# Latent attention prepared inside the selected-token loop: three batches, roots by batch, splits on ScalarE and Pool

**Trace summary.** How to read it: one execution, slowest core, us unless ns; L and a number is a source line. 1 busy time by engine, 2 the same in 40 slices (tenths; PEclk the granted TensorE clock), 3 DMA queues, 4 the chain that set the end, 5 groups by cost and what they waited for, 6 DMA issues and landing times.

```text
span 941.1 us, 26344 instructions
## 1 busy us (share of the span) xinstructions
PE 801.6 (85%) x10856; PEld 568.7 (60%) x10856; DVE 603.0 (64%) x1778; ACT 375.3 (40%) x897; POOL 121.7 (13%) x259
## 2 busy tenths in 40 slices
PE   3579999975649999998994799999958999999996
PEld 2456766664535777777773355556535677777775
DVE  5856777575754677685765466667543667776664
ACT  2432232221514444443341156666723544443442
POOL 5110000000100010000002533441000001000000
PEclk9978989696979999999996589999979999999998
DMA  5000000000000000000000433223000000000000
GB/s 206 1 2 2 2 2 3 1 3 1 1 0 2 2 3 2 3 3 2 2 1 8 129 83 85 70 83 90 2 0 2 2 3 3 2 3 2 12 13 23
DMA packets 13781, 20.28 MB, mean 22 GB/s; under 512 B 1504, under 2 KB 12128, under 8 KB 12256
## 3 DMA queue, kind: packets, MB, share of 16 engines
q1 hardware_dynamic: 13520, 18.41, 6.7%
q10 hardware_dynamic: 144, 0.20, 0.1%
HBM read 14.28 MB, written 4.19 MB: 20 GB/s over the span
## 4 chain that ended last, share of the span: by engine, by line
PE 67%; DVE 15%; issue 9%; ACT 6%; POOL 2%; DMA 1%; DVEq 0%; SPq 0%; POOLq 0%; ACTq 0%
PE bank L1563 7%; PE bank L1625 7%; PE bank L1594 4%; PE bank L1616 3%; PE bank L1570 3%; PE bank L1651 3%; PE bank L1042 3%; PE bank L633 2%; PE bank L1063 2%; PE bank L1076 2%; PE bank L1813 2%; PE bank L1610 2%; PE bank L1766 2%; PE bank L1752 2%; PE bank L1760 1%
## 5 line engine op out<-in xcount | busy, mean ns | idle before, releaser
L1357 DVE TENSOR_REDUCE arena<-bank 128x2 f32<-128x512 f32 x128 | 85.1, 688 | 53.5 <-PE bank L1042 52.9
L1180 ACT ACTIVATE arena<-bank 128x512 f32<-128x512 f32 x128 | 74.5, 593 | 51.2 <-PE bank L1063 50.4
L1563 PE MATMUL bank<-arena,w_sb 128*128 128x256 f32 x256 | 74.7, 417 | 1.3 <-ACT arena L1887 1.3
L1908 ACT ACTIVATE arena<-bank 128x768 f32<-128x768 f32 x64 | 51.8, 810 | 44.2 <-PE bank L1616 44.2
L2117 DVE TENSOR_REDUCE arena<-bank 128x4 f32<-128x768 f32 x64 | 60.8, 950 | 10.7 <-PE bank L1594 10.6
L1563 PEld LDWEIGHTS bank<-arena,w_sb 128*128 128x128 f32 x256 | 45.7, 198 | 19.2 <-issue 12.8
L1625 PE MATMUL bank<-arena 128*32 128x192 f32 (+2 forms) x1536 | 54.4, 274 | 1.2 <-DVE x L2132 1.2
L2109 DVE TENSOR_SCALAR arena<-bank 128x512 f32<-128x512 f32 x32 | 22.1, 692 | 51.8 <-PE bank L1563 51.8
L1625 PEld LDWEIGHTS bank<-arena 128*32 128x32 f32 x1536 | 42.3, 109 | 18.9 <-issue 13.5
L1042 PE MATMUL bank<-arena 72*128 72x256 bf16 x256 | 52.6, 293 | 1.1 <-DVE arena L1357 1.1
L1594 PE MATMUL bank<-arena 64*64 64x128 f32 (+1 forms) x1024 | 46.3, 297 | 8.0 <-DVE arena L2117 6.3
(11 more groups left out here) (280 smaller groups left out, 1757.9 us busy)
## 6 DMA issues: line engine op xcount, KB each, us to landing
arena<-q_dram SPq DMA_DIRECT2D x24, 192.0 KB
arena<-k_dram SPq DMA_DIRECT2D x24, 192.0 KB
w_sb<-w_dram SPq DMA_DIRECT2D x2, 1514.5 KB, 10.8
q_dram<-arena SPq DMA_DIRECT2D x24, 64.0 KB, 2.8
k_dram<-arena SPq DMA_DIRECT2D x24, 64.0 KB, 2.0
x<-x_dram SPq DMA_DIRECT2D x4, 256.0 KB, 4.6
out_dram<-x SPq DMA_DIRECT2D x4, 256.0 KB, 2.3
arena<-arena SPq DMA_DIRECT2D x32, 4.0 KB
```

The lines of the kernel that those rows point to most:

```text
L1180: act.activation(a_pT[:, u % (2 * GROUP), :, :].rearrange("p k t -> p (k t)"), bank[2 + u % 2][:, :], ACT.Exp).then_inc(S["p"], 1)
L1357: dve.tensor_reduce(a_mx[:, i % 2, :, u % GROUP], bank[s % 2][:, :].rearrange("p (h k) -> p h k", h=HALVES), AX_X, ALU.max, negate=True).t ...
L1563: ins = pe.matmul(to[:, j * T:(j + 1) * T], w_sb[:, at:at + P], g_zT[b % 2][:], start=True, stop=True)
```

**Starting point.**

| what | value |
|---|---|
| median of 3 runs | 945.3 us (944.01 to 949.57) |
| profiled execution | 942.98 us, span 941.1 us |
| PE busy | 801.6 us (85%) |
| DVE busy | 603.0 us (64%) |
| ACT busy | 375.3 us (40%) |
| POOL busy | 121.7 us (13%) |
| chain that ended last | PE 67%, DVE 15%, issue 9%, ACT 6%, POOL 2%, DMA 1% |

**Task.**

```python
x = x + 0.5 * _L1_ffn_ref(_layernorm(x), ...)
x = x + _L1_attn_ref(_layernorm(x), ...)

def _layernorm(x, eps=1e-05):
    return (x - mean(x)) / sqrt(var(x) + eps)

def _L1_attn_ref(x, Wq, bq, Wl, bl, Wk, bk, Wv, bv, Wo, bo):   # 16 heads of 8
    q = (x @ Wq + bq).reshape(B, S, H, Dh)
    latent = x @ Wl + bl                                       # 32 wide
    k = (latent @ Wk + bk).reshape(B, S, H, Dh)
    v = (latent @ Wv + bv).reshape(B, S, H, Dh)
    attn = softmax(einsum('bihd,bjhd->bhij', q, k) * Dh ** -0.5)
    out = einsum('bhij,bjhd->bihd', attn, v).reshape(B, S, D)
    return out @ Wo + bo
```

**Change tried.** The preparation of the latent batches 0, 1 and 2 (EARLY = 3) moves from the latent stage into passes 2 to 7 of R1's token loop. Batch n has its root at pass 2 + n (`early_root`, and Ln and Exp in `early_scalar`), its normalisation and turn at pass 3 + n, its query and latent projection at 4 + n, its keys and values at 5 + n. The root is taken for two tiles at a time for these batches; the root of the last ten tiles is started at the beginning of the latent stage and finished (`rest_of_root`) after the seventh maximum. The latent loop starts at b = -1 and prepares batches 3 to 7 at b = 0 to 4, as before.

The split changes for all batches: ScalarE writes the high part (`high_q`, and the second copy in `copy_keys`), and POOL does three steps: subtraction, rounding, subtraction straight to the third part. POOL also splits batch 0. POOL's fills of `a_v` start after R1's first batch. SP issues all spills and loads of batches 0 to 2 ahead of its loop. The memory of the latent stage is laid out from another offset.

```diff
+        EARLY_TURN, EARLY_Q, EARLY_KV = ({3 + n: n for n in range(EARLY)}, {4 + n: n for n in range(EARLY)},
+                                         {5 + n: n for n in range(EARLY)})
+        EARLY_ROOT = {2 + n: n for n in range(EARLY)}
+        def high_q(act, S, n):
+            act.wait_ge(S["q"], n + 1)
+            wait(act, S["spilled_q"], 48 * n)
+            act.activation(a_parts[0][:, 0, :], a_q[:], ACT.Copy).then_inc(S["high"], 1)
+        def copy_keys(act, S, n, frm):
+            wait(act, S["split"], 2 * SPLIT * n)
+            act.activation(a_kf[:], frm[:, 0:T], ACT.Copy).then_inc(S["kv"], 1)
+            wait(act, S["spilled_k"], 48 * n)
+            act.activation(a_parts[1][:, 0, :], frm[:, 0:T], ACT.Copy).then_inc(S["high"], 1)
+        def early_tensor(pe, S, at):
+            if at in EARLY_KV:
+                n = EARLY_KV[at]
+                pe.wait_ge(S["kv"], 3 * n + 1)
+                pe.wait_ge(S["q"], n + 1)
...
+            if at in EARLY_Q:
+                pe.wait_ge(S["yT"], EARLY_Q[at] + 1)
...
+        def early_scalar(act, S, at):
+            if at in EARLY_KV:
+                n = EARLY_KV[at]
+                high_q(act, S, n)
+                act.wait_ge(S["kv_psum"], n + 1)
+                copy_keys(act, S, n, bank[5])
...
+            if at in EARLY_Q:
...
+            if at in EARLY_ROOT:
+                inv_sqrt_scalar(act, S["roots_before"] + n + 1, 1, tiles_of(n))
+        def early_q(dve, S, at):
+            if at in EARLY_Q:
+                n = EARLY_Q[at]
+                dve.wait_ge(S["kv"], 3 * n + 1)
+                wait(dve, S["split"], 2 * SPLIT * (n - 1) + SPLIT)
+                dve.tensor_scalar(a_q[:], bank[6][:, 0:T], w("a_bq"), SCALE_A, ALU.add, ALU.mult).then_inc(S["q"], 1)
         def latent_tensor(pe, S, prev):
-            pe.wait_ge(*prev)
-            pe.wait_ge(S["begin"], norm_links(0) + 1)
...
-            turn_y(0)
-            project_q(0)
-            project_kv(0)
-            for b in range(1 - PREP, B + 1):
-                ahead, now, behind = b + PREP < B, 0 <= b < B, b >= 1
+            for b in range(-1, B + 1):
+                ahead, now, behind = EARLY <= b + PREP < B, 0 <= b < B, b >= 1
...
             def copy_kv(n):
+                high_q(act, S, n)
                 act.wait_ge(S["kv_psum"], n + 1)
-                wait(act, S["split"], 2 * SPLIT * n)
-                act.activation(a_kf[:], bank[7][:, 0:T], ACT.Copy).then_inc(S["kv"], 1)
+                copy_keys(act, S, n, bank[7])
                 wait(act, S["o_psum"], 2 * NGROUPS * (n - PREP))
...
         def split(eng, S, n, j):
+            eng.wait_ge(S["high"], 2 * n + j + 1)
             wait(eng, S["split"], at)
-            rounded(eng, part[:, 0, :], src[:]).then_inc(S["split"], 1)
+            eng.tensor_tensor(a_rest[:], src[:], part[:, 0, :], ALU.subtract).then_inc(S["split"], 1)
             eng.wait_ge(S["split"], at + 1)
-            eng.tensor_tensor(a_rest[:, 0, :], src[:], part[:, 0, :], ALU.subtract).then_inc(S["split"], 1)
+            rounded(eng, part[:, 1, :], a_rest[:]).then_inc(S["split"], 1)
             eng.wait_ge(S["split"], at + 2)
-            rounded(eng, part[:, 1, :], a_rest[:, 0, :]).then_inc(S["split"], 1)
-            eng.wait_ge(S["split"], at + 3)
-            eng.tensor_tensor(a_rest[:, 1, :], a_rest[:, 0, :], part[:, 1, :], ALU.subtract).then_inc(S["split"], 1)
-            eng.wait_ge(S["split"], at + 4)
-            rounded(eng, part[:, 2, :], a_rest[:, 1, :]).then_inc(S["split"], 1)
+            eng.tensor_tensor(part[:, 2, :], a_rest[:], part[:, 1, :], ALU.subtract).then_inc(S["split"], 1)
...
         def latent_sync(sp, S, prev):
             sp.wait_ge(S["filled"], FILLED)
-            for j in range(2):
-                spill(0, j)
-            for b in range(1 - PREP, B):
+            for n in range(EARLY):
+                for j in range(2):
+                    spill(n, j)
+                for j in range(2):
+                    for part in range(PARTS):
+                        gather(n, j, part)
+            for b in range(-1, B):
...
         def latent_vector(dve, S, prev):
-            link(dve.memset(a_lat[LATENT:LATENT + 1, :], 1.0))
-            norm_vector(dve, S, link, [])
+            link(aggregate(dve, range(TILES - HALVES, TILES)))
+            link(dve.tensor_scalar(rs_a[:, 0, EARLY_TILES:TILES], mean_var[:, EARLY_TILES:TILES, 1], 1e-5, None, ALU.add))
+            dve.sem_inc(root_in, 1)
...
-            normalise_batch(0)
-            copy_q(0)
-            split(dve, S, 0, 0)
-            split(dve, S, 0, 1)
...
+                    if b < 0 and u == 10:
+                        rest_of_root()
```

`early_tensor` issues the projections of queries and latent into bank 6 and of keys and values into bank 5; `early_turn` the two transposes of batch n into bank 0. `early_banks_read` and `early_turn_read` wait until the copies out of these banks are done. `early_normalise` has the four root steps and the two normalisations. `S["next"]` is the latent stage for R1 and nothing for R2. TensorE's pass:

```diff
+                at = b - S["first"]
+                if S["next"]:
+                    early_banks_read(pe, S["next"], at - 1)
                 heavy_scores(b)
                 if not first:
                     pe.wait_ge(S["hv"], b + 1)
...
                     gather(b + 1)
                 if not first:
                     heavy_project_out(b - 1)
+                if S["next"]:
+                    early_turn_read(pe, S["next"], at - 1)
                 heavy_turn(b)
                 if not last:
                     project_k(b + 1)
+                if S["next"]:
+                    early_tensor(pe, S["next"], at)
                 if not first:
                     put_back(b - 1, 1 - parity)
                 if not last:
...
                 heavy_values(b)
                 if not last:
                     project_v(b + 1)
+                if S["next"]:
+                    early_turn(pe, S["next"], at)
```

ScalarE's pass:

```diff
                 if not first:
                     copy_heavy_out(b - 1)
+                at = b - S["first"]
+                if S["next"]:
+                    early_turn_copy(act, S["next"], at - 1)
                 heavy_exponentials(b)
                 if not last:
                     copy_x(b + 1)
+                    copy_k(b + 1)
+                if S["next"]:
+                    early_scalar(act, S["next"], at)
                 if not last:
-                    copy_k(b + 1)
                     copy_v(b + 1)
```

VectorE's pass:

```diff
+            if S["next"]:
+                early, early_end = chain(dve, S["next"]["begin"], EARLY_LINKS + norm_links(0), 0, upto=EARLY_LINKS)
+
             def heavy(b, parity, first, last):
+                at = b - S["first"]
                 if not last:
                     pick(b + 1)
                 dve.wait_ge(S["hs_psum"], b + 1)
...
                                             AX_X, ALU.max, negate=True)
                 ins.then_inc(S["hmx"], 1)
 
+                if S["next"]:
+                    early_normalise(dve, S["next"], early, early_end, at)
+                    early_root(dve, S["next"], early, at)
                 if not first:
                     heavy_output(b - 1)
                 if not last:
...
                     copy_heavy_q(b + 1)
                 if not first:
                     token_stats(dve, S, b - 1)
+                if S["next"]:
+                    early_q(dve, S["next"], at)
                 dve.wait_ge(S["horder"], 2 * b + 1)
```

More of the change, by code:

```diff
@@ L981, in build @@
         a_lat = stage("a_lat", [LATENT + 1, T])
+        a_rest = stage("a_rest", [P, T])
+        a_identb = stage("a_identb", [P, P // 2]).bitcast(BF16)
+        a_v = [stage(f"a_v{n}", [P, AH * HALVES * VCOLS]).rearrange("p (u k c) -> p u k c", u=AH, k=HALVES)
+               for n in range(VDEEP)]
         a_mx = stage("a_mx", [P, 2, HALVES, GROUP])
@@ new lines, in early_q, with early_normalise @@
+        def early_q(dve, S, at):
+            if at in EARLY_Q:
+                n = EARLY_Q[at]
+                dve.wait_ge(S["kv"], 3 * n + 1)
+                wait(dve, S["split"], 2 * SPLIT * (n - 1) + SPLIT)
+                dve.tensor_scalar(a_q[:], bank[6][:, 0:T], w("a_bq"), SCALE_A, ALU.add, ALU.mult).then_inc(S["q"], 1)
+        def early_normalise(dve, S, link, end, at):
+            if at in EARLY_TURN:
+                n = EARLY_TURN[at]
+                improve_root(dve, S, link, n + 1, 1, rstd[:, tiles_of(n)].unsqueeze(1), tiles_of(n))
+                if n == EARLY - 1:
+                    end()
+                wait(dve, S["yT_psum"], n)
+                for h in range(HALVES):
+                    ins = normalise(dve, a_y[:, h:h + 1, :], h, n * HALVES + h)
+                ins.then_inc(S["y"], 1)
@@ L1190, in copy_back @@
                 act.activation(a_oT[:], bank[7][:, 0:T], ACT.Copy).then_inc(S["oT"], 1)
-            copy_y(0)
-            copy_latent(0)
-            act.wait_ge(S["filled"], FILLED)
-            copy_kv(0)
-            for b in range(1 - PREP, B + 1):
-                ahead, now, behind = b + PREP < B, 0 <= b < B, b >= 1
+            for b in range(-1, B + 1):
+                ahead, now, behind = EARLY <= b + PREP < B, 0 <= b < B, b >= 1
                 for u in range(AH):
@@ L1290, in spill @@
                 for i in range(PARTS):
```

(8 more changed lines are left out.)

104 lines of the change are left out of this document (79 added, 25 removed).

**Estimate beforehand.** The prediction saw a hole of waits between the first routed stage's token loop and the latent attention as the bound. 17.1 us gained minus 5.0 given back made 12.1 less, 933.2 us from 945.3, range 926 to 941.

**After the run.** The edit saved 1.0% of the run time.

| what | before | after |
|---|---|---|
| median of 8 runs each, side by side | 944.65 us (939.62 to 949.57) | 934.76 us (930.80 to 940.13) |
| ratio after to before, 95% interval | | 0.9899 (0.9869 to 0.9929) |
| profiled execution | 942.98 us, span 941.1 | 935.93 us, span 934.1 |

The change saves about 1%, 9.9 us by the medians, where 12.1 were forecast. In a later series beside other kernels the same program gave 935.8 us (12 runs) against 945.44 and a ratio of 0.993 (0.9895 to 0.9964).

A forecast was written before the change was run, and what follows sets the result against it.

The forecast's parts named there:

- The start of the loop proper: Latent stage: first turned scores at 524.3 instead of 541.44, 17.1 us earlier.
- from the first maximum to the first turned scores: Latent stage start, 514.3 to 524.3: eleven maxima 7.9 us, rest of root 0.88, waits for POOL's rounding 0.7.
- The token loop: First routed stage: projections and query copies 6.73 us plus contention 1.0, so the loop ends 7.7 us later.
- the query copy: VectorE in token-loop passes 4 and 5: 0.48 us each, counted in full where picks follow; not counted in pass 6.
- The transposes and the root: Token loop: two transposes per batch (0.44 us) and VectorE's early root steps fit into existing waits, costed at nothing.
- Pass 7: Last token-loop pass: keys and values projection 1.04 us ahead of the put-back, 0.59 hidden, 0.45 remaining.
- Contention: Token loop: VectorE's picks beside POOL's fills and a split, 0.5 us each, 1.0 in all; ends 0 and 3.
- The latent loop: Five preparing passes: POOL's late start delays the turn of the maxima 1.0 us each, 5.0 us; ends 0 and 8.
- absorb the new order: First rival, latent loop: the new order costs nothing there, 17.1 us gained, 928.2 us; chance 0.15.
- The loads: Second rival, SP's queue: early spills and loads delay the first placing of maxima, four us later, 937.3; chance 0.20.
- the third rival: Token-loop passes 5 and 6: clock falls to 1.2 GHz, 20.2 us more, 953 us; chance 0.08.
- the sum: Whole kernel: 17.1 us gained at the boundary minus 5.0 in the latent loop, 12.1 us less.

The follow-up runs named there:

- the moved fills: Changed kernel with POOL making both high parts in the latent loop and its value-buffer fills started after pass 2's picks; 927.01 and 928.82 us.
- third_split_after: Kernel of the moved fills, with POOL's split of the third early batch put off until the token loop and its statistics are through; 932.11 us.

**Why the prediction was nearly right.**

- **The start of the loop proper.** 17.1 us sooner was forecast; measured from pass 0 it is 105.2 - 88.0 = 17.2. That it fits to 0.1 us is luck: the token loop ended 1.2 us later than summed, but the way from the last put-back to the first maximum was 0.4 us shorter (3.10 for 3.49, which before led to the variance that the prediction counted from), and from the first maximum to the first turned scores it took 9.15 us where 10.0 were summed.
- **The token loop.** 8.9 us longer where 7.7 was forecast. From scores to scores pass 4 is 1.17 us longer (forecast 1.56), pass 5 2.64 (2.60) and pass 6 2.66 (2.12). Together that is 6.47 us where 6.28 were forecast, but the query copy counts one pass later than the prediction put it: VectorE's copy late in pass 4 delays the picks at the start of pass 5, that of pass 5 the picks of pass 6, and TensorE's gather (L1856) waits for them, 0.41 and 0.64 us. The copy of pass 6 has no picks behind it, and it delays nothing up to the scores of pass 7, as the prediction said. The scores of pass 7 do stand behind it in the profile, after 0.76 us of idle weight loads, but the kernel before has the same 0.76 there (last line) without any copy, and in both kernels the scores start 1.06 us after the start of the values' projection:

```profile
480.60 0.92 PE L1856 MATMUL bank<-arena 128*128 128x192 f32 x4 [0.41 <-DVE arena L2371]
...
489.72 0.66 DVE L2492 TENSOR_TENSOR arena<-arena 128x256 f32<-128x256 f32 x1
...
491.66 0.92 PE L1856 MATMUL bank<-arena 128*128 128x192 f32 x4 [0.64 <-DVE arena L2371]
...
500.80 0.43 PEld L1897 LDWEIGHTS bank<-arena 64*64 64x64 f32 x16 [0.76 <-DVE arena L1115]
```

```profile
492.52 0.43 PEld L1778 LDWEIGHTS bank<-arena 64*64 64x64 f32 x16 [0.76 <-issue]
```

- **The transposes and the root.** Pass 3 is 0.22 us longer through the two transposes, and the scores of pass 4 are that much nearer to its gather, so they cost nothing in the end, as forecast; so did the root steps.
- **Pass 7.** 1.39 us up to the last put-back, not 0.45. The addition of the put-back of batch 6 is 0.71 later, VectorE's product beside Pool's split takes 0.85 us instead of 0.42, and the turn behind it runs 0.25 longer (0.69 us instead of 0.44), because the clock has fallen to 0.50 by then (at 508.1; in the kernel before it fell at 500.5, behind this turn).
- **Contention.** 1.0 us was forecast, for two picks. Three losses are on the path: 0.84 in pass 2 (shown by the moved fills), 0.43 in pass 7 (gone in third_split_after), and 0.23 at the start of pass 6, where the product of 489.72 has taken 0.66 us instead of 0.43 beside Pool's step of 489.43 and holds up the picks; this last is read from the trace and no run takes it away. Together 1.5 us. How Pool holds VectorE up shows in the ends:

```profile
508.27 0.67 POOL L1351 TENSOR_TENSOR arena<-arena 128x256 bf16<-128x256 f32 x1
508.38 0.85 DVE L2492 TENSOR_TENSOR arena<-arena 128x256 f32<-128x256 f32 x1
```

The product ends 0.29 us after Pool's step, as the picks ended 0.08 after the fills. The Trainium skill's page SBUF — State Buffer, section "Who interferes with whom", says that the operation that comes second waits for the other one. These ends agree with it in that none comes ahead of Pool's, but they come only 0.08 and 0.29 us behind, less than the 0.28 and 0.42 that the operations take alone. By its rule the prediction's estimate was 2.6 us. The loss came to 1.5, since the picks met Pool in pass 2 only, and one product on the path met it in pass 5 and one in pass 7.

- **The latent loop.** 5.0 forecast, 5.9 measured: 1.14 instead of 1.0 a pass, with Pool's share at 1.03 and the copies inside it but for 0.11. In the two passes up to the first addition 2.45 was lost, 0.17 more than 2 x 1.14. This is the term that was sized too small, by 0.9 us.
- **Rivals.** The latent loop did not absorb the new order. The loads were issued five microseconds ahead of the first placing, and third_split_after shows what a later split would have cost. The clock was 1.00 throughout passes 4 to 6, so the third rival did not come about.
- **What the sum lacked** is the second routed stage. From pass 0 to the last addition the change saves 11.9 us, against 12.1 forecast (with 0.6 us won in the last pass, which the prediction had not summed and which by luck makes up for most of the latent loop's 0.9). 4.1 of it is gone by the end, 3.8 through the clock's later return. That this leaves 7.8 in the traces and 9.9 in the medians is within the ratio's interval; whether other executions of either kernel have the other return, the few traces do not tell.

**What to carry to other kernels.**

When work is split between two engines, look at when the first operand exists: a helper that is issued late in its own queue can cost more than the steps that it saves, and moving one instruction up by one head gave back three quarters of the loss. Work moved under a loop must be read against the helper that now runs beside it: here VectorE's picks took 0.62 and 1.05 us instead of 0.28 beside Pool's fills. It must also be read against the next pass, since a copy late in one pass shows up as a wait in the next. An idle time with a new releaser need not be a new wait: compare its length with the kernel before. After a change in one stage, check the clock in the next one, since what was won can be given back there.

**What the runs showed that was not expected.**

- The same kernel repeats its stretches to about 0.1 us, and even the clock's return to 0.5 us, while the start of the token loop differs by 16 us between executions (432.4 to 448.2, over all kernels).
- The granted clock at the start of a stage can differ between kernels that have the same instructions there, and repeats with each of them: it costs about 4 us of 248. Why was not found.
- A query copy and a product that read PSUM beside Pool kept their times (0.46 and 0.41 us at 499.95 and 500.34, during Pool's step of 0.64 at 499.87), while the product with both inputs in SBUF right after took 0.75.
